# Page stage of a fused graph, recurrent and expert kernel: the combination of a page's two experts is moved one page later in VectorE's order

## What was changed

In VectorE's order the combination moves from two pages behind to three pages behind; at the last page two combinations stand ahead of `gelu_lower`, so that the end is as before. The row buffers become ten, their loads signal on four semaphores in place of one for each buffer, and a load waits besides until the load four pages before it has landed. The output buffers become four instead of eight. Some semaphores that were used for two purposes early in the kernel are split in two, under new names (`var_ready`, `rstd_ready`, `roots_exps`, `setup_ready`); who waits for what stays the same.

```diff
-NOUT = 8
 NLD = 4
-XR = 7
+XR = 10
+NXL = 4
...
-        outb, out_i = ring("outb", NOUT, [P, D]), ring("out_i", NOUT, [P, 1], U32)
+        outb, out_i = ring("outb", 4, [P, D]), ring("out_i", 4, [P, 1], U32)
...
-        page_loaded = [sem(f"page_loaded{i}") for i in range(XR)]
+        page_loaded = [sem(f"page_loaded{i}") for i in range(NXL)]
...
-        out_stored = [sem(f"out_stored{i}") for i in range(NOUT)]
+        out_stored = [sem(f"out_stored{i}") for i in range(4)]
...
-            sp.wait_ge(setup_ready, 2)
+            sp.wait_ge(prep_ready, 1)
...
                 if t >= XR:
                     sp.wait_ge(out_ready, t - XR + 1)
-                sp.dma_start(Xp[t % XR][:], xs_d[bass.ds(rows[t % ROWS], P), :]).then_inc(page_loaded[t % XR], 16)
-            for i in range(NOUT):
-                sp.wait_ge(out_stored[i], 16 * len(range(i, PAGES, NOUT)))
+                if t >= NXL:
+                    sp.wait_ge(page_loaded[t % NXL], 16 * (t // NXL))
+                sp.dma_start(Xp[t % XR][:], xs_d[bass.ds(rows[t % ROWS], P), :]).then_inc(page_loaded[t % NXL], 16)
+            for i in range(4):
+                sp.wait_ge(out_stored[i], 16 * len(range(i, PAGES, 4)))
...
-                pe.wait_ge(page_loaded[t % XR], 16 * (t // XR + 1))
+                pe.wait_ge(page_loaded[t % NXL], 16 * (t // NXL + 1))
...
-                if t >= NOUT:
-                    dve.wait_ge(out_stored[t % NOUT], 16 * (t // NOUT))
+                if t >= 4:
+                    dve.wait_ge(out_stored[t % 4], 16 * (t // 4))
...
             for t in range(PAGES):
-                if t >= 2:
+                if t >= 3:
+                    combine(t - 3)
+                if t == PAGES - 1:
                     combine(t - 2)
                 gelu_lower(t)
```

More of the change, by code:

```diff
@@ L288, in build @@
          R_ready, dbc_sb, gwT_sb, bd_ready, z_ps, z_ready, h_ps, h_act, h_dve, s_ps, s_ready, sp_ps, sp_ready, z2_ps,
-         z2_ready, exp_in, gate_ready, relu_ready, fused_ready, f_ps, x1_ready, pool_chain,
-         setup_ready, state_ready, var_ready, rstd_ready, dgs_ready, roots_exps, tiny_ready) = (sem(n) for n in (
+         z2_ready, exp_in, exp_out, gate_ready, relu_ready, fused_ready, f_ps, x1_ready, pool_chain,
+         setup_ready, state_ready, var_a, rstd_a, dgs_ready, dgr_ready, rstd_first, var_first, tiny_ready) = (sem(n) for n in (
             "ln_nodes_ready", "ln_nodes_stored", "XA_loaded", "A1_ready", "Apk_ready", "Dg_ready", "adjT25_ps", "dbc_ps",
             "gwT_ps", "bp_ps", "R_ready", "dbc_sb", "gwT_sb", "bd_ready", "z_ps", "z_ready", "h_ps", "h_act", "h_dve",
-            "s_ps", "s_ready", "sp_ps", "sp_ready", "z2_ps", "z2_ready", "exp_in", "gate_ready", "relu_ready",
+            "s_ps", "s_ready", "sp_ps", "sp_ready", "z2_ps", "z2_ready", "exp_in", "exp_out", "gate_ready", "relu_ready",
             "fused_ready", "f_ps", "x1_ready", "pool_chain", "setup_ready",
-            "state_ready", "var_ready", "rstd_ready", "dgs_ready", "roots_exps", "tiny_ready"))
+            "state_ready", "var_a", "rstd_a", "dgs_ready", "dgr_ready", "rstd_first", "var_first", "tiny_ready"))
         (io_ps, g_ps, gates_ready, cell_ready, tanh_ready, h1_ready, h32_ready, h2_ready, hc_ready,
@@ L308, in build @@
          logits_ps, brg_ps, brg_ready, dif_ready, th_ready, oneh_ready, rank_ps, rank_read, count_ps, slot_ready, wrg_ready,
-         beta_ready, fold_ps, folded_w, biased, squares_ready, folded_ready, mx_ps, mx_ready, powers_ready, tri_ready,
+         beta_ready, fold_ps, folded_w, biased, prep_ready, squares_ready, folded_ready, mx_ps, mx_ready, powers_ready, tri_ready,
          whi_ready, wlo_ready, biases_ready, diag_ready_t, table_ps, table_ready,
@@ L313, in build @@
             "logits_ps", "brg_ps", "brg_ready", "dif_ready", "th_ready", "oneh_ready", "rank_ps", "rank_read",
-            "count_ps", "slot_ready", "wrg_ready", "beta_ready", "fold_ps", "folded_w", "biased", "squares_ready", "folded_ready",
+            "count_ps", "slot_ready", "wrg_ready", "beta_ready", "fold_ps", "folded_w", "biased", "prep_ready", "squares_ready", "folded_ready",
             "mx_ps", "mx_ready", "powers_ready", "tri_ready", "whi_ready", "wlo_ready", "biases_ready", "diag_ready_t", "table_ps", "table_ready",
@@ L468, in _ @@
             pool.wait_ge(tiny_ready, 3)
-            pool.wait_ge(var_ready, 1)
+            pool.wait_ge(var_a, 1)
             link(tp.tensor_tensor(rs_a[:], mv_a[:, :, 1], bc(eps2[:, 0:1], [P, NTILE]), ALU.add))
-            tp.tensor_tensor(rs_a[:], rs_a[:], bc(mhalf[:, 0:1], [P, NTILE]), ALU.pow).then_inc(rstd_ready, 1)
+            tp.tensor_tensor(rs_a[:], rs_a[:], bc(mhalf[:, 0:1], [P, NTILE]), ALU.pow).then_inc(rstd_a, 1)
             tp.memset(S[:], 0.0).then_inc(gates_ready, 1)
@@ L513, in _ @@
             tp.memset(folded[:], 0.0)
-            tp.tensor_copy(onesh[:], ones).then_inc(setup_ready, 1)
+            tp.tensor_copy(onesh[:], ones).then_inc(prep_ready, 1)
             pool.wait_ge(gwT_sb, 1)
@@ L524, in _ @@
             for G in range(2):
-                pool.wait_ge(var_ready, G + 2)
+                pool.wait_ge(var_first, G + 1)
                 link(pw(ve_x[:], mv_x[:, :, 1], eps2[:], ALU.add))
-                pw(rs_x[:], ve_x[:], mhalf[:], ALU.pow).then_inc((rstd_ready, x_rstd)[G], 1)
+                pw(rs_x[:], ve_x[:], mhalf[:], ALU.pow).then_inc((rstd_first, x_rstd)[G], 1)
             def y_power(G):
@@ L688, in _ @@
                 pool.wait_ge(out_ready, t + 1)
-                pool.indirect_dma_start(out_rows, bass.IndirectOffsetOnAxis(out_i[t % NOUT][:, 0:1], 0), outb[t % NOUT][:], None,
-                                        bounds_check=B * T - 1, oob_is_err=False).then_inc(out_stored[t % NOUT], 16)
+                pool.indirect_dma_start(out_rows, bass.IndirectOffsetOnAxis(out_i[t % 4][:, 0:1], 0), outb[t % 4][:], None,
+                                        bounds_check=B * T - 1, oob_is_err=False).then_inc(out_stored[t % 4], 16)
         @block.tensor
@@ L1074, in _ @@
             act.wait_ge(dgs_ready, 1)
-            av(dgr[:], dgs[:], ACT.Sqrt).then_inc(roots_exps, 1)
+            av(dgr[:], dgs[:], ACT.Sqrt).then_inc(dgr_ready, 1)
             act.wait_ge(exp_in, 1)
-            av(fe[:], fw[:], ACT.Exp, bias=fmax[:, 0:1], accum_out=fs[:]).then_inc(roots_exps, 1)
+            av(fe[:], fw[:], ACT.Exp, bias=fmax[:, 0:1], accum_out=fs[:]).then_inc(exp_out, 1)
             for c in range(4):
@@ L1159, in groups @@
                         if once and (q4, s) == (3, 2):
-                            act.wait_ge(setup_ready, 2)
+                            act.wait_ge(prep_ready, 1)
                             act.wait_ge(ld_bias, 16 * 8)
@@ L1271, in _ @@
                 ins = v.bn_aggr(mv_a[:, i, :], st_a[:, i, :])
-            ins.then_inc(var_ready, 1)
-            dve.wait_ge(rstd_ready, 1)
+            ins.then_inc(var_a, 1)
+            dve.wait_ge(rstd_a, 1)
             for i in range(NTILE):
@@ L1292, in _ @@
             v.scalar_tensor_tensor(out=dgs[:], in0=dgm[:], scalar=0.0, in1=dgm[:], op0=ALU.is_equal, op1=ALU.add).then_inc(dgs_ready, 1)
-            dve.wait_ge(roots_exps, 1)
+            dve.wait_ge(dgr_ready, 1)
             link(v.reciprocal(dgr[:], dgr[:]))
@@ L1335, in _ @@
                                 Dbc[:, b0:b1, OFF[g]:OFF[g + 1]], ALU.mult).then_inc(s_ready, 1)
-            dve.wait_ge(roots_exps, 2)
+            dve.wait_ge(exp_out, 1)
             link(v.reciprocal(fr[:], fs[:]))
@@ L1364, in _ @@
                     ins = v.bn_aggr(mv_x[:, i, :], st_x[:, i, :])
-                ins.then_inc(var_ready, 1)
-                dve.wait_ge((rstd_ready, x_rstd)[G], 2 - G)
+                ins.then_inc(var_first, 1)
+                dve.wait_ge((rstd_first, x_rstd)[G], 1)
                 if G == 0:
@@ L1639, in combine @@
                 dve.wait_ge(l2_ps, t + 1)
[L1640 to L1641 removed]
+                if t >= 4:
+                    dve.wait_ge(out_stored[t % 4], 16 * (t // 4))
                 ins = v.scalar_tensor_tensor(out=ra[t % 2][:], in0=y[:, 0:P], scalar=x[:, 2 * P:2 * P + 1], in1=x[:, 0:P], op0=ALU.mult, op1=ALU.add)
[L1643 removed]
+                v.tensor_scalar(out_i[t % 4][:], x[:, 2 * P + 2:2 * P + 3], valid[:, t:t + 1], float(SKIP), ALU.mult, ALU.add)
                 link(ins)
[L1645 removed]
+                v.scalar_tensor_tensor(out=outb[t % 4][:], in0=y[:, P:2 * P], scalar=x[:, 2 * P + 1:2 * P + 2], in1=ra[t % 2][:], op0=ALU.mult, op1=ALU.add).then_inc(out_ready, 1)
             page_lower(0)
```

## The computation

```python
top_vals, top_idx = jax.lax.top_k(logits, 2)
w = jax.nn.softmax(top_vals, axis=-1)
for e in range(8):
    h = gelu(xn @ W1[e] + b1[e])          # 128 -> 256
    y = y + (h @ W2[e] + b2[e]) * w_full[..., e, None]   # 256 -> 128
x = x + y
```

## Baseline

| | us |
|---|---|
| Time, median of 3 runs | 870.4 (867.45 to 872.46) |
| Time of the profiled execution | 872.07 |
| Span of the profiled execution | 870.3 |
| PE busy | 688.5 |
| DVE busy | 618.9 |
| ACT busy | 431.9 |
| POOL busy | 309.5 |

### One profiled run, no edit

One profiled execution on the slowest core, in us unless ns is written; L12 is line 12 of the kernel. 1 busy time (PEld: TensorE's weight loads), 2 busy tenths in 40 slices (PEclk: granted clock), 3 DMA queues, 4 the chain that ended last, 5 costly groups with the idle time before them and its releaser, 6 DMA issues.

```text
span 870.3 us, 23444 instructions
## 1 busy us (share of the span) xinstructions
PE 688.5 (79%) x7545; PEld 493.1 (57%) x7545; DVE 618.9 (71%) x3004; ACT 431.9 (50%) x1572; POOL 309.5 (36%) x486
## 2 busy tenths in 40 slices
PE   0995898888878787878888888888683899878994
PEld 0774665554445454545454545676561688777883
DVE  5334777777777777777777777486575488777894
ACT  1113565444444445454545454253432588777883
POOL 4700112322232222222121212357677255445553
PEclk9997655555555555555555555798896899999997
DMA  5993111101111111111111110544322333333330
GB/s 132 163 228 113 32 43 32 44 31 43 30 42 31 42 31 43 30 42 30 42 31 43 35 43 18 181 143 154 120 89 102 85 97 106 92 94 95 104 96 7
DMA packets 75403, 64.38 MB, mean 74 GB/s; under 512 B 8344, under 2 KB 72189, under 8 KB 75309
## 3 DMA queue, kind: packets, MB, share of 16 engines
q1 hardware_dynamic: 67715, 50.31, 22.1%
q0 software_dynamic: 5984, 12.74, 4.0%
q10 hardware_dynamic: 1636, 0.48, 0.2%
HBM read 37.94 MB, written 27.32 MB: 75 GB/s over the span
## 4 chain that ended last, share of the span: by engine, by line
PE 37%; DVE 30%; ACT 17%; issue 12%; POOL 1%; another core or an unknown queue 0%; DMA 0%; DVEq 0%; POOLq 0%; SPq 0%; ACTq 0%
PE pb L811 10%; DVE pb L1460 8%; ACT tanh_c L1130 5%; DVE h L1462 5%; ACT GC L1126 4%; ACT S L1128 3%; PE pb L1029 3%; PE pb L848 2%; PE pb L1012 2%; DVE glo L1633 2%; PE pb L1014 2%; PE pb L875 2%; ACT adjT L1145 2%; PE pb L725 2%; PE pb L1013 1%
## 5 line engine op out<-in xcount | busy, mean ns | idle before, releaser
L811 PEld LDWEIGHTS pb<-h,vp 128*128 128x128 bf16 x3840 | 142.3, 106 | 190.8 <-DVE h L1462 187.8
L811 PE MATMUL pb<-h,vp 128*128 128x32 f16 x3840 | 171.3, 190 | 54.8 <-DVE h L1462 41.4
L689 POOL DMA_INDIRECT out<-outb,out_i x91 | 91.0, 999 | 95.6 <-DVE outb L1645 70.0
L780 PE MATMUL pb<-xbuf,us 128*128 128x256 f32 x198 | 117.5, 699 | 0.0
L1126 ACT ACTIVATE GC<-pb 128x32 f32<-128x32 f32 x256 | 51.2, 200 | 129.8 <-PE pb L811 129.8
L1460 DVE TENSOR_TENSOR_SCAN pb<-S,GC 128x64 f32<-128x64 f32 x256 | 77.4, 302 | 32.2 <-ACT S L1128 18.5
L1130 ACT ACTIVATE tanh_c<-pb 128x32 f32<-128x32 f32 x256 | 50.6, 198 | 96.1 <-DVE pb L1460 96.1
L1462 DVE SCALAR_TENSOR_TENSOR h<-S,tanh_c 128x32 f16<-128x32 f32 x256 | 49.3, 192 | 67.5 <-ACT tanh_c L1130 67.5
L1012 PE MATMUL pb<-xT,w 128*128 128x128 f16 x364 | 66.4, 221 | 23.2 <-DVE xT L1627 18.3
L1236 ACT ACTIVATE Gl<-pb,pw 128x512 f32<-128x512 f32 x91 | 62.5, 687 | 26.8 <-PE pb L1014 23.4
L1633 DVE SCALAR_TENSOR_TENSOR glo<-Gl,pw,ghi 128x512 f16<-128x512 f32 x91 | 68.1, 749 | 9.4 <-ACT ghi L1242 6.0
(11 more groups left out here) (331 smaller groups left out, 1629.1 us busy)
## 6 DMA issues: line engine op xcount, KB each, us to landing
Xp<-xs_d SPq DMA_DIRECT2D x91, 130.0 KB
adjn<-in_adj SPq DMA_DIRECT2D x32, 256.0 KB, 2.7
x_d<-x2s SPq DMA_DIRECT2D x33, 128.0 KB, 1.8
y_d<-ys SPq DMA_DIRECT2D x33, 128.0 KB, 1.8
X<-in_x SPq DMA_DIRECT2D x4, 912.0 KB, 18.5
xs_d<-zrow SPq DMA_DIRECT2D x1, 3640.0 KB, 13.9
yr<-y_d SPq DMA_DIRECT2D x8, 256.0 KB
x2r<-x_d SPq DMA_DIRECT2D x8, 256.0 KB
```

The source lines that it names most:

```text
L689: pool.indirect_dma_start(out_rows, bass.IndirectOffsetOnAxis(out_i[t % NOUT][:, 0:1], 0), outb[t % NOUT][:], None, bounds_check=B * T - 1 ...
L780: mm(o, us[:, q, :], xbuf[:], start=False, stop=False, skip_group_check=True)
L811: return mm(o, vp[p][:, q, :], h[:], start=False, stop=True, skip_group_check=True)
```

## Forecast, written ahead of the run

Slow stretches were taken as bound by VectorE's combination waiting for layer 2. Winning 8.8 us, with buffers, signals and ends at nothing, gave 872.07 - 8.8 = 863.3 us profiled, 861.6 on the runs' scale; range 853 to 872.

## On the chip

Faster: a run takes 1.4% less time than it did.

The changed kernel takes 861.25 us (median of 7 runs, 859.97 to 863.25), the kernel before, run beside it, 873.84 (median of 7, 867.45 to 882.4). The ratio is 0.9862, 95% interval 0.9832 to 0.9892. The profiled execution of the changed kernel took 861.31 us, its span is 859.5 us; against the profiled execution of before that is 10.8 us less. TensorE's granted clock is 1.00 (2.4 GHz) from 690 to 840 us in both profiles.

A forecast was written before the change was run, and what follows sets the result against it.

The forecast's parts named there:

- Two circles: Page stage: two different circles of waits set the quick and slow rhythms, 3.58 and 4.40 us for two pages.
- the slow one: Page stage: circle through layer 2 and the waiting combination, 2.20 us a page, 1.47 after the change, no longer deciding.
- quick circle: Page stage: gelu, its upper part, `gelu_lower`, `page_lower`, layer 1, gelu two pages on; 1.79 us a page, left alone.
- The size of the surplus: Slow stretches of the page stage: 12.55 us above the quick rhythm, of which 8.8 us would be won.
- two stops that were left in: Page stage, at 733.44 and 789.29: 1.04 and 2.68 us with no cause seen in VectorE's order, expected to stay.
- The more careful end: Slow stretches, with PE as late as it was: 1.82 us a page, so only 6.9 us won.
- The end at nothing: End of the page stage, two combinations ahead of the last `gelu_lower`: order kept, so costed at nothing.
- Four output buffers at nothing: Combination waits for the store four pages back: 3.3 us to spare, costed at nothing; upper bound 19 us more.
- Ten row buffers and four signals at nothing: Row loads: issued two pages earlier against their use, new wait only on SP; costed at nothing, bound 1 us.
- Quicker too: Rival, page stage: gelu starts without its rest after the matmul, 1.67 us a page, 851.6 us; chance 0.12.
- PE is the bound: Rival, slow stretches: matmuls really take that long, pages stay at 2.07, time 870.4 us; chance 0.25, shared with another wait.
- Stores bind: Rival, output stores: four buffers too few, 880 us if stores take 8.0 us; chance 0.08, shared with loads.

The follow-up runs named there:

- the kernel with three ahead and fixed experts: The changed kernel with transpose, evacuation and lower part three pages ahead instead of two, every page using the same two experts at fixed addresses: 894.71 us, ratio 1.004.
- three ahead: The changed kernel with transpose, evacuation and lower part of the transposed rows three pages ahead instead of two: 883.23 us, ratio 1.01.
- the last run: The kernel with three ahead and fixed experts, also without the products with the lower parts of both layers' weights: 872.13 us, ratio 0.9787.

## Afterwards

### Why the prediction was right, point by point

**Two circles, and the combination closes the slow one: right.** Its idle time went from 22.0 to 0.4 us, the steps of 2.03 to 2.07 went to 1.75 to 1.78, and the wait moved to `gelu_lower`, as forecast. The order alone gives 1.7% without the buffers, the buffers without the order nothing; and the combination between the two lower parts, which has no wait either, makes a page 2.13 us on average, near the 2.12 of the lengthened quick circle.

**The size of the surplus: 12.3 us against 8.8.** The quick rhythm came out at (160.7 - 2.35) / 90 = 1.76 us, not 1.786; that is 2.4 us. Of the two stops that were left in (3.72 us), 2.35 stayed; 1.4 us more. (8.8 and these are 12.6; the 0.3 between is what the stretches that were quick before had below 1.786.) The more careful end, 1.82 with PE as late as before, did not occur: the lateness went with the slow circle. By the semaphore events of the trace, layer 2's signal came on average 0.19 us after the modelled end of its last matmul before, and 0.08 after (in the 76 and 61 of 91 pages for which the trace has the event).

**The end at nothing: wrong by 1.0 us.** "Keep their order" was read off VectorE alone; the price is on POOL, which gets three results in a row. With the 0.6 us by which the stage starts later, this takes back nearly half of the 3.5 us that the surplus gave beyond the forecast: the profiled executions lie 10.8 us apart, where 8.8 were forecast.

**The number: partly luck.** 861.6 was forecast and 861.25 measured, but the parts agree less well. The profiled execution was forecast at 863.3 and took 861.31. The forecast then took off 1.7 us, by which before's profiled execution lay above its median; the changed kernel's lies only 0.06 above. The two nearly cancel. Against the before that was run beside it (873.84) the gain is 12.6 us, not 8.8.

**Four output buffers at nothing: right.** No wait for a store after. Two buffers would cost some 3%.

**Ten row buffers and four signals at nothing: right in the sum, wrong in the reason.** They bring nothing with the old order, but the new order needs them: with seven, the loads arrive a turn late and PE's register load behind the transpose is late every fourth page; the order alone is 1.3% short of the full change. The stop at 733, which the prediction left in because it saw no cause in VectorE's order, is such a late register load too, and went. On the chip of the result no run parts the order from the buffers. It was noted that a load waits for a combination "a turn later"; what seven buffers would have cost in that order was not worked out.

**The rivals.** "Quicker too" (851.6) did not happen: gelu still starts about half a microsecond after its last matmul. "PE is the bound" is refuted for the changed kernel: 26 matmuls go in 1.76 us, for 90 pages. The Trainium skill, "TensorE: Matmul & The Clock Gate", section Back-to-back issue gap, gives some 81 ns for each matmul in a stream of weight loads and matmuls of 128 columns. By that, as an estimate, 26 are 2.1 us a page; the changed kernel's 1.76 us are 68 ns each, so the figure is no floor here, though the kernel with three ahead and fixed experts comes to 2.12 by its stops. "Stores bind" did not happen with four.

**How far the gain carries.** The forecast was made on an execution in which two stretches were quick by themselves. On the chips where before takes 892 us, its pages seem to go by the slow circle nearly all the way (2.15 us in the run with the buffers alone, which takes as long; before itself was not profiled there), and the same change wins 3% instead of 1.4%: by the forecast's own steps (2.15 - 1.786) x 90 = 33 us, where 28 were measured.

### What to carry to other kernels

Don't average a stage: cut it by rhythm, and for each rhythm follow the chain of who waits for whom once around, until it comes back to the same instruction some pages later; its length over that number of pages is the page time, and an instruction that closes the longest circle is worth moving by one turn. Then look at what the moved instruction releases: a consumer that runs a turn later needs buffers for a turn more, or the loads inherit the wait. When a circle is opened, bound the next limit by a run before counting on it: three ahead should have given 1.6 us a page and gave 1.94.

### What the runs showed of the hardware that was not expected

PE's sequencer does the register load (0.85 us, for four pages' offsets) in its own order, and in the order alone it starts only 0.32 to 0.52 us after a row load has landed, for which the transpose ahead of it waits: the late DMA shows as 3.4 us at most in PE's waits for DMAs, and as 15.4 us under the name of issue.

PE's results can reach other engines 1 to 2 us after the modelled end of their matmul (above, 767.23 for the transpose and 768.66 for its evacuation), and PE itself then starts matmuls in small groups with rests of about 0.5 us. The kernel with three ahead and fixed experts had six such stops between 740 and 800 us, where the granted clock was 1.00 throughout (2.4 GHz). Where pages go at 1.50 us it happens mostly every 8 to 12 us. PE's register work, late row loads and a PE without gaps are each excluded as the one condition, by runs in which they were absent and the stops were not (the row loads by the list of waits alone, which has none for them in the last run). The cause stays open.

The one stop that stayed in the changed kernel may be another thing: it is tied to a place in the program. In nine of the ten profiles with transposes two pages ahead, on every chip, with and without the register loads, the longest step from gelu to gelu is the 54th or the 55th of the 90 (2.80 to 5.68 us), though its time in the span goes from 777 to 802 us; only with two output buffers is another one longer. Two kernels also change their average page there: the one with the combination between the lower parts goes from 2.23 to 2.02 us, the changed kernel with three ahead from 2.03 to 1.80. No run tested why. One candidate is the loading of the program's own instructions, a DMA queue that the profile lists (`q8 instruction: 19, 0.31, 0.8%` for the changed kernel, 690 to 850 us): in each of the nine profiles packets of two such queues start less than 3.5 us from the start of the long step. But they also come together where nothing stops, at 793.4 and 793.5 us in the changed kernel.

Open too is why before takes 875 us on one chip and 892 on another, while the changed kernel takes 861 to 864 us on either.
